# K's transfers through the DRAM scratch are issued by ScalarE instead of SyncE

**Trace summary.** How to read it: one execution, slowest core, us unless ns; L and a number is a source line. 1 busy time by engine, 2 the same in 40 slices (tenths; PEclk the granted TensorE clock), 3 DMA queues, 4 the chain that set the end, 5 groups by cost and what they waited for, 6 DMA issues and landing times.

```text
span 2915.4 us, 39130 instructions
## 1 busy us (share of the span) xinstructions
PE 2643.4 (91%) x10992; PEld 1134.5 (39%) x10992; DVE 1577.3 (54%) x2970; ACT 1450.6 (50%) x2326; POOL 966.1 (33%) x776
## 2 busy tenths in 40 slices
PE   3777989989898998989899898999989899899998
PEld 2123343443434344343444424344343434434344
DVE  4436365564745557374664736556464565736442
ACT  0645545464554645545364554536555364554532
POOL 1333242432324233242423314243242433324235
PEclk8688999999999999999999999999999999999999
DMA  4342150421505133051412405142151512315011
GB/s 112 80 90 63 30 109 27 83 63 38 106 31 102 37 69 77 25 113 33 79 60 52 93 26 107 32 80 66 36 106 29 95 44 59 86 29 104 28 47 51
DMA packets 104982, 189.22 MB, mean 65 GB/s; under 512 B 14065, under 2 KB 63473, under 8 KB 101745
## 3 DMA queue, kind: packets, MB, share of 16 engines
q1 hardware_dynamic: 104816, 187.73, 28.8%
HBM read 144.69 MB, written 34.08 MB: 61 GB/s over the span
## 4 chain that ended last, share of the span: by engine, by line
PE 42%; issue 24%; DVE 12%; POOL 9%; DMA 8%; ACT 3%; SPq 1%; POOLq 0%; DVEq 0%; ACTq 0%
PE S L821 12%; PE S L807 6%; DVE pt L1050 5%; POOL ff L488 4%; DMA part_rows<-pt 3%; DMA ks<-part_rows 3%; PE Y L726 3%; PE S L783 3%; POOL pt L504 2%; PE G L726 2%; PE G L728 2%; POOL in_lo L495 2%; PE G L727 2%; DVE ff L1013 2%; PE U L726 2%
## 5 line engine op out<-in xcount | busy, mean ns | idle before, releaser
L598 ACT ACTIVATE pt<-S 128x512 f32<-128x512 f32 x1024 | 553.9, 596 | 347.9 <-PE S L807 347.9
L495 POOL TENSOR_TENSOR in_lo<-ff,in_hi 128x512 fp32r<-128x512 f32 x288 | 376.6, 1308 | 1038.8 <-ACT in_hi L576 1038.8
L1013 DVE SCALAR_TENSOR_TENSOR ff<-ff,G 128x512 f32<-128x512 f32 x288 | 197.1, 685 | 668.5 <-ACT ff L570 665.7
L821 PE MATMUL S<-pt,v_s 128*32 128x512 f32 x2048 | 523.0, 605 | 0.8 <-DVE nrm L1081 0.8
L488 POOL TENSOR_TENSOR ff<-ff,cb 128x512 f32<-128x512 f32 x256 | 327.6, 1280 | 539.3 <-DVE ff L1013 539.3
L587 ACT ACTIVATE pt<-S 128x1024 bf16<-128x1024 f32 x384 | 391.6, 1022 | 178.9 <-PE S L783 120.9
L783 PE MATMUL S<-ks,qs 96*128 96x512 bf16 x1024 | 313.1, 406 | 109.1 <-DMA ks<-part_rows 77.3
L726 PE MATMUL G<-h_hi,wgu_hi 128*128 128x512 f32 x576 | 336.6, 584 | 31.9 <-DVE h_lo L1133 31.9
L726 PE MATMUL U<-h_hi,wgu_hi 128*128 128x512 f32 x576 | 346.1, 601 | 4.8 <-DVE ff L1019 4.8
L726 PE MATMUL Y<-in_hi,wd_hi 128*128 128x512 f32 x576 | 325.9, 566 | 3.1 <-POOL in_lo L495 3.1
L1050 DVE TENSOR_TENSOR pt<-pt 128x2048 bf16<-128x2048 bf16 (+3 forms) x384 | 315.0, 820 | 9.9
(11 more groups left out here) (141 smaller groups left out, 3163.8 us busy)
## 6 DMA issues: line engine op xcount, KB each, us to landing
cb<-combine_rows SPq DMA_DIRECT2D x256, 256.0 KB, 3.2
part_rows<-pt SPq DMA_DIRECT2D x64, 384.0 KB, 6.4
qs<-part_rows SPq DMA_DIRECT2D x96, 256.0 KB, 10.0
ks<-part_rows SPq DMA_DIRECT2D x96, 256.0 KB, 8.8
xa<-x SPq DMA_DIRECT2D x32, 512.0 KB, 4.6
x<-xa SPq DMA_DIRECT2D x16, 512.0 KB, 2.9
out<-x SPq DMA_DIRECT2D x16, 512.0 KB, 4.7
x<-wffn SPq DMA_DIRECT2D x9, 384.0 KB, 3.7
```

The source lines that it names most:

```text
L495: pool.tensor_tensor(in_lo[:, e % 2, :], ff[:, e % 2, :], in_hi[:, e % 2, :].bitcast(F32), ALU.subtract).then_inc(s_fp, 1)
L598: act.activation(pt[:, g % 2, j, :], S[s % 3], ACT.Exp, scale=SM_SCALE).then_inc(s_ex, 1)
L821: mm = pe.matmul(O[32 * j:32 * j + 32, :], v_s[:, kt, h * VW:h * VW + 32], pt[:, g % 2, j, :], start=(kt == 0), stop=(kt == TT - 1))
L1013: dve.scalar_tensor_tensor(ff[:, e % 2, :], ff[:, e % 2, :], 1.0, G[:, :], ALU.add, ALU.mult).then_inc(s_fd, 1)
```

**Old kernel.**

| | us |
|---|---|
| time before, median of 3 runs (2918.5 to 2921.65) | 2920.42 |
| profiled execution: its own time | 2917.28 |
| profiled execution: span | 2915.4 |
| busy: TensorE | 2643.4 (91%) |
| busy: VectorE | 1577.3 (54%) |
| busy: ScalarE | 1450.6 (50%) |
| busy: GpSimd | 966.1 (33%) |
| K reads, issue to landing, median | 8.8 |
| Q reads, issue to landing, median | 10.0 |
| writes to part_rows, issue to landing, median | 6.4 |

**Task.**

```python
mod = (silu(c) @ wmod).reshape(16, 6, 1, -1)          # sa, ca, ga, sb, cb, gb; ga, gb bounded away from 0
h = layernorm(x) * (1 + ca) + sa
q, k, v = split_heads(h @ qkv_w.T + qkv_b)             # 16 heads of 16 features
q, k = rope(q), rope(k)
attn = softmax(einsum("bhnd,bhmd->bhnm", q, k) * 0.25)
x = x + ga * (merge_heads(attn @ v) @ proj_w.T + proj_b)
h = layernorm(x) * (1 + cb) + sb
# router: sigmoid scores, best 2 of 4 groups, best 4 experts, weights normed to 2.5
y = sum over e of combine[:, e] * (silu(h @ w_gate[e]) * (h @ w_up[e])) @ w_down[e]
x = x + gb * (y + shared_experts(h))
```

**Change tried.** The K half of `write_parts` and `stack` leaves SyncE's program and stands in ScalarE's: `write_k` at the end of slot TAIL + 1, `stack_k` at the end of slot TAIL + 2, behind `h_evac`; for the first element both stand ahead of the first iteration. Q's half stays on SyncE. Semaphores, counts, transfers and their sizes stay as they were.

```diff
@@ -349,24 +349,24 @@
                         .rearrange("o h n -> o (h n)").rearrange("o (r q) -> o r q", q=P)
                     sp.dma_start(dst, mT[:, half, part, :]).then_inc(s_mrow[half], 16)
 
-            def write_parts(n, t):
+            def write_q(n):
 
                 for r in range(2):
-                    sp.wait_ge(s_pp, PART_STEPS * n + 4 * t + 3 + r)
+                    sp.wait_ge(s_pp, PART_STEPS * n + 3 + r)
                     sp.nop(nofuse=True)
                     if r == 0 and later(n):
                         sp.wait_ge(s_stk, 16 * STACK_DMAS * n)
                         sp.nop(nofuse=True)
-                    dst = part_rows[t, :, r * HALF:(r + 1) * HALF, :, :].rearrange("a d h n -> (d h) a n")
-                    sp.dma_start(dst, parts[t][:, :, r, :]).then_inc(s_prow[t], 16)
-
-            def stack(n, t):
-
-                sp.wait_ge(s_prow[t], 32 * n + 32)
+                    dst = part_rows[0, :, r * HALF:(r + 1) * HALF, :, :].rearrange("a d h n -> (d h) a n")
+                    sp.dma_start(dst, parts[0][:, :, r, :]).then_inc(s_prow[0], 16)
+
+            def stack_q(n):
+
+                sp.wait_ge(s_prow[0], 32 * n + 32)
                 sp.nop(nofuse=True)
                 for g in range(GROUPS):
-                    dst = (qs, ks)[t][g * HD:(g + 1) * HD, :, :].rearrange("d h n -> d (h n)")
-                    src = part_rows[t, (Q_PART, K_PART)[t][g], :, :, :].rearrange("d h n -> d (h n)")
+                    dst = qs[g * HD:(g + 1) * HD, :, :].rearrange("d h n -> d (h n)")
+                    src = part_rows[0, Q_PART[g], :, :, :].rearrange("d h n -> d (h n)")
                     sp.dma_start(dst, src).then_inc(s_stk, 16)
 
             def load_x_ln(b, first):
@@ -435,12 +435,9 @@
                     if e == LN1_TURN:
                         load_x_res(b, last)
                     if e == TAIL and not last:
-                        write_parts(b + 1, 0)
+                        write_q(b + 1)
                     if e == TAIL + 1 and not last:
-                        stack(b + 1, 0)
-                        write_parts(b + 1, 1)
-                    if e == TAIL + 2 and not last:
-                        stack(b + 1, 1)
+                        stack_q(b + 1)
                 combine_rows(b)
                 if not first:
                     store(f)
@@ -459,10 +456,8 @@
                              (qkb_s[:, :], qkb), (pb_s[:, :], pb), (pw_s[:, :, :], pw)):
                 sp.dma_start(dst, src).then_inc(s_const, 16)
             sp.dma_start(wqkv_v, wqkv.rearrange("(c p) n -> p c n", p=P)).then_inc(s_wq, 16)
-            write_parts(0, 0)
-            stack(0, 0)
-            write_parts(0, 1)
-            stack(0, 1)
+            write_q(0)
+            stack_q(0)
             iteration(0, first=True)
             with sp.Fori(1, NB - 1) as b:
                 iteration(b)
@@ -612,6 +607,26 @@
                     else:
                         act.wait_ge(s_pp, PART_STEPS * n + 4 * t + r + 1)
                     act.activation(parts[t][:, which, r, :], rope_a[r], ACT.Copy).then_inc(s_pa, 1)
+
+            def write_k(n):
+
+                for r in range(2):
+                    act.wait_ge(s_pp, PART_STEPS * n + 7 + r)
+                    act.nop(nofuse=True)
+                    if r == 0 and later(n):
+                        act.wait_ge(s_stk, 16 * STACK_DMAS * n)
+                        act.nop(nofuse=True)
+                    dst = part_rows[1, :, r * HALF:(r + 1) * HALF, :, :].rearrange("a d h n -> (d h) a n")
+                    act.dma_start(dst, parts[1][:, :, r, :]).then_inc(s_prow[1], 16)
+
+            def stack_k(n):
+
+                act.wait_ge(s_prow[1], 32 * n + 32)
+                act.nop(nofuse=True)
+                for g in range(GROUPS):
+                    dst = ks[g * HD:(g + 1) * HD, :, :].rearrange("d h n -> d (h n)")
+                    src = part_rows[1, K_PART[g], :, :, :].rearrange("d h n -> d (h n)")
+                    act.dma_start(dst, src).then_inc(s_stk, 16)
 
             def proj_evac(b, c):
 
@@ -693,8 +708,12 @@
                         if not last:
                             part_copies(b + 1, 1, 0, (0,))
                         proj_evac(b, 1)
+                    if e == TAIL + 1 and not last:
+                        write_k(b + 1)
                     if e == TAIL + 2:
                         h_evac(b)
+                        if not last:
+                            stack_k(b + 1)
                     if e == TAIL + 3:
                         router_tanh(b)
                 gate_tanh(b, 0)
@@ -709,6 +728,8 @@
             for t in range(2):
                 part_copies(0, t, 0)
                 part_copies(0, t, 1)
+            write_k(0)
+            stack_k(0)
             iteration(0, first=True)
             with act.Fori(1, NB - 1) as b:
                 iteration(b)
```

**Predicted.** TensorE (91% busy) bounds the kernel, K's stacking the step between elements. 2920.4 us plus 3.0 per element 14 times (+42), less 5 at the start, gives 2957, trimmed for overlap to 2955 us, range 2900 to 2995.

**After the run.** Slower: a run takes 2.1% more time than it did.

| | before | after |
|---|---|---|
| time, median (4 runs each), us | 2920.26 | 2981.23 (2974.82 to 2984.99) |
| ratio, 95% interval | | 1.0207 (1.0188 to 1.0226) |
| profiled execution: its own time, span, us | 2917.28, 2915.4 | 2974.82, 2973.0 |
| TensorE busy, us | 2643.4 | 2646.5 |
| mean granted clock of TensorE | 0.963 | 0.958 |

A forecast was written before the change was run, and what follows sets the result against it.

The forecast's parts named there:

- What could be won: TensorE's waits for ks between batch elements: at most 3.7 us per element can be won.
- the stop behind the evacuation of h: On ScalarE, ahead of the tanh begun at 1256.20: waiting for K's writes, then six reads issued, 2.64 us on SyncE.
- the chain of the tanh: ScalarE's tail: tanh 8 us late, then copy, router's tanh and copy of h; tail ends 6.7 us later.
- The 1.3 us of slack: In ScalarE's tail: about 1.3 us of the tanh's 8 us delay is slack, leaving 6.7 us.
- when K's writes land: Out of SyncE's queue, K's writes land 0 to 5 us earlier, likeliest at 1261.5 instead of 1263.98.
- the prediction's own sum: Per element: tail 6.7 us later, 3.7 repaid by the vanished wait, +3.0 us; 14 times, less 5 at the start.
- a gain of 5 us at the very start: TensorE's longest wait for ks, 25.1 us, taken as the start: may give about 5 us more.
- The way to a faster kernel: Queues overlap well, K's writes land at 1257.5, 1.0 us won 14 times: 2901 us; chance 0.22 of faster by over 0.2%.

**Why the prediction had the direction right and the loss too small.**

**The main cause.** ScalarE works in program order. The change made it stand still, in the slot that feeds the router, until K's writes had landed, and then issue six reads: 10.7 us in front of one tanh, in each of 14 elements. With K's reads and their wait alone moved to ScalarE the kernel took 2984.1 us, as with the whole change (2981.2); with K's writes alone moved it took 2912.7, as before (2917.3 beside it).

**What could be won.** The prediction held that TensorE waits 3.7 us per element for K, and that no more could be won between elements. It was so: the wait vanished between elements (77.3 us in 15 waits fell to a single one of 26.6).

**Where ScalarE waits, and what hangs on it.** The prediction named the stop behind the evacuation of h, 2.64 us of issuing (2.69 in the tail shown), and the chain of the tanh, the copy of the expert's input, the router's tanh and the copy of h behind it. That is where it happens, with one link more: TensorE's new wait, 103.5 us in 15 times, is for the copy of the router's logits, which the prediction did not name and which stands between that tanh and that copy in ScalarE's program. The 1.3 us of slack in this chain were given without a row. In the tail shown, counted from the issue of Q's reads, the tanh begins 10.7 us later than before and the copy of h 9.1 us later, so 1.6 us were slack. A kernel in which ScalarE only waited took 2949.6 us (1.0107 of before), so wait and issuing share the loss: per element 2.3 us for the wait of 8.2, and 2.6 for the issuing of 2.7.

**The step that failed: when K's writes land.** The prediction had them land 0 to 5 us earlier, likeliest 2.5, once they had a queue of their own. They land at the same moment: from the issue of Q's reads to that of K's reads it is 18.01 us before and 18.04 after. It is Q's 1.5 MB of reads in flight that make them late, in either queue: with Q's reads held back K's writes landed in 2.7 us instead of 14.6, and the kernel took 2924.7 us. The Trainium skill, "DMA: Bandwidth & Descriptors", section "Issuing engines are not separate DMA queues", says that transfers started by SyncE, ScalarE or GpSimd all run on the same 16 DMA engines and interleave, whoever started them. The trace agrees in this: nothing landed earlier for the second queue. With 0 in place of 2.5 the prediction's own sum has the tanh 10.4 us late and the tail 10.4 - 1.3 - 3.7 = 5.4 us longer per element (1.3 being slack and 3.7 repaid), and the tail shown is 5.4 us longer. That makes 2920.4 + 14 * 5.4 - 5 = 2991 us. Measured from one element to the next it is 4.9 us; in the rows shown the granted clock behind the tail is 1.00 instead of 0.84, but that this is what gives back the 0.5 us was not tested.

**The start.** The prediction put a gain of 5 us at the very start. It is not there: the first wait for K grew from 25.1 to 26.6 us. But the first iteration gained 10 us (186.73 to 176.68 us from the 2nd to the 3rd element), in a place that the prediction did not look at: SyncE, no longer held at K's landing, issued the last expert weights before K's reads, and not after them. The other kernels bear this out. With K's reads issued by SyncE again, and K's writes alone, or K's writes and the wait, on ScalarE, the last two loads again come behind K's reads, and the step takes 187.9 us in both. With K's reads alone on ScalarE the last load is issued 2.6 us behind the first of them (210.80 against 208.19 us) and the step takes 184.8 us, whereas in the changed kernel it is issued 0.12 us ahead of them (210.46 against 210.58). No kernel changed the order of the loads alone. So errors partly cancelled, by luck: the landing time and the missing gain at the start made the forecast loss too small, the first iteration and the 0.5 us per element made it too large, and 61 us were measured where 35 were forecast.

**The way to a faster kernel.** The prediction allowed for one, if K's writes landed 6.5 us earlier, with Q's reads in flight. Of the kernels that were run with Q's reads in flight (before, after, K's writes alone moved, K's reads alone moved, K's writes and the wait moved) none had, in the tail looked at, its K reads issued sooner than 18.0 us behind the Q reads, and in the other tails from the 3rd element on none sooner than 17.6.

**What to carry to other kernels.**

Before a transfer that depends on another one is moved to a compute engine, compare the moment at which the first one lands with the moment at which that engine reaches the wait. For all the time between, everything behind the wait in program order stands still (here 8.2 us per element), while on SyncE it held up only the weights of the first iteration. The second issuing queue brought no earlier landing here, so take a landing time from all the bytes in flight at that time, and not from the queue. Let the first iteration be looked at by itself, as transfers that only it has may be freed or blocked by the same move.

**What the runs showed of the hardware.**

- K's writes (2 transfers of 384 KB) took 14.6 us, median from issue to landing, with 1.5 MB of reads in another queue issued 1.9 us ahead of them, and 2.7 us with those reads held back. They came through no sooner than when they stood behind those reads in one queue: counted from the issue of the reads, 18.04 us in a queue of their own and 18.01 in the same one. The Trainium skill, "DMA: Bandwidth & Descriptors", section "Queues, rings and completion order", has each DMA engine take turns between its queues, packet by packet. The 18.04 us show that this gave the smaller and later set of transfers no earlier end; how the turns fell was not read from these traces.
- Issuing a read took 442 ns on ScalarE (median of 96) and 419 on SyncE before. An issue does not wait for the activation ahead of it to end: with the Q reads held back the first K reads were issued at 1267.14 us, while the first activation of the evacuation of h ran from 1266.83 to 1267.61 and the second began at 1267.51.
